# First norm in one row operation with the residual on ScalarE, and 64-row products of the delta stage in two row groups

### What is the reference?

```python
h = _layernorm(x)                       # eps 1e-05; xc below is this row-normed x
# _L0_attn_ref(resid=h, ...), cut:
x = resid * lax.rsqrt(jnp.mean(resid * resid, -1, keepdims=True) + EPS) * norm_w
xe = x @ in_w.T                         # then a causal convolution over 4 tokens and silu: xs
delta = jax.nn.softplus(xs @ wd1.T @ wd2.T + wd2_b)     # wd1: 64 x 256, wd2: 256 x 64
Bm = xs @ wb.T
Cm = xs @ wc.T
# the scan over the tokens gives y; the kernel keeps X = x + h and adds y's projection later
return resid + y
```

### What was edited?

In the first norm the rows are written in one operation, with the product of the two inverse roots (`rr`, multiplied on GpSimd) as scale; `xc` and GpSimd's addition are gone. VectorE makes two small tables for each part, `more` = 1 + rstd and `less` = -mean * rstd, and ScalarE, after it has moved a transposed chunk, writes `X * more + less` back to `X`, one operation for each tile. In the delta stage the narrow product has its 64 outputs twice, in partitions 0 to 63 and 64 to 127, and the two halves of the wide product read one copy each, so that they stand in different row groups of TensorE. VectorE clamps the next chunk before it takes the maximum of this one.

```diff
@@ -119,14 +119,14 @@
         sem = sem_maker(nc, ctx, tag)
         sb = lambda name, shape, dt=F32: ctx.enter_context(nc.sbuf_tensor(f"{tag}_{name}", shape, dt))
         stat, vchain, var_ready, rstd_ready = sem("stat"), sem("vchain"), sem("var_ready"), sem("rstd_ready")
-        rows_ready, turned, evac, kept, centred = sem("rows_ready"), sem("turned"), sem("evac"), sem("kept"), sem("centred")
-        square_ready, rr_ready = sem("square_ready"), sem("rr_ready")
+        rows_ready, turned, evac, scales = sem("rows_ready"), sem("turned"), sem("evac"), sem("scales")
+        square_ready, rooted, rr_ready = sem("square_ready"), sem("rooted"), sem("rr_ready")
         R = 4
         PARTS = 4
         PT = NT // PARTS
         st = sb("st", [P, NT, 6])
         a, b, mean, var, rstd, rr = (sb(n, [P, NT]) for n in ("a", "b", "mean", "var", "rstd", "rr"))
-        xc = sb("xc", [P, R, TPC, D])
+        more, less = (sb(n, [P, NT]) for n in ("more", "less"))
         xr = sb("xr", [P, R, TPC, D])
 
         rows = lambda c: g.rows[:, c * TPC:(c + 1) * TPC, :] if keep else xr[:, c % R]
@@ -167,6 +167,8 @@
                     ch.link(ve.tensor_tensor(b[:, h], rstd[:, h], rstd[:, h], ALU.mult))
                     ch.link(ve.tensor_tensor(b[:, h], b[:, h], var[:, h], ALU.mult))
                     ve.tensor_scalar(b[:, h], b[:, h], EPS, None, ALU.add).then_inc(square_ready, 1)
+                    ve.tensor_scalar(more[:, h], rstd[:, h], 1.0, None, ALU.add)
+                    ve.scalar_tensor_tensor(less[:, h], mean[:, h], -1.0, rstd[:, h], ALU.mult, ALU.mult).then_inc(scales, 1)
 
                 def normalise(part):
                     for c in range(part * PT // TPC, (part + 1) * PT // TPC):
@@ -176,19 +178,12 @@
 
                         if c >= R and not keep:
                             ve.wait_ge(turned, c - R + 1)
-                            if rms:
-                                ve.wait_ge(kept, c - R + 1)
+                        scale = rr if rms else rstd
                         for j in range(TPC):
                             t = c * TPC + j
-                            ins = ve.tensor_scalar((xc[:, k] if rms else rows(c))[:, j, :], g.X[:, t, :], mean[:, t:t + 1], rstd[:, t:t + 1],
+                            ins = ve.tensor_scalar(rows(c)[:, j, :], g.X[:, t, :], mean[:, t:t + 1], scale[:, t:t + 1],
                                                    ALU.subtract, ALU.mult)
-                        if not rms:
-                            ins.then_inc(rows_ready, 1)
-                        else:
-                            ins.then_inc(centred, 1)
-                            ve.wait_ge(centred, c + 1)
-                            over = rr[:, c * TPC:(c + 1) * TPC].rearrange("p (a o) -> p a o", o=1).broadcast_to([P, TPC, D])
-                            ve.tensor_tensor(rows(c), xc[:, k], over, ALU.mult).then_inc(rows_ready, 1)
+                        ins.then_inc(rows_ready, 1)
 
 
                 steps = (moments, square, normalise) if rms else (moments, normalise)
@@ -207,15 +202,11 @@
                 def root_of_square(part):
                     h = slice(part * PT, (part + 1) * PT)
                     pool.wait_ge(square_ready, part + 1)
-                    pool.tensor_tensor(rr[:, h], b[:, h], g.neghalf[:, h], ALU.pow).then_inc(rr_ready, 1)
-
-                def add_residual(part):
-                    for c in range(part * PT // TPC, (part + 1) * PT // TPC):
-                        tiles = slice(c * TPC, (c + 1) * TPC)
-                        pool.wait_ge(centred, c + 1)
-                        pool.tensor_tensor(g.X[:, tiles, :], g.X[:, tiles, :], xc[:, c % R], ALU.add).then_inc(kept, 1)
-
-                steps = (root, root_of_square, add_residual) if rms else (root,)
+                    pool.tensor_tensor(b[:, h], b[:, h], g.neghalf[:, h], ALU.pow).then_inc(rooted, 1)
+                    pool.wait_ge(rooted, part + 1)
+                    pool.tensor_tensor(rr[:, h], b[:, h], rstd[:, h], ALU.mult).then_inc(rr_ready, 1)
+
+                steps = (root, root_of_square) if rms else (root,)
                 for k in range(PARTS + len(steps) - 1):
                     for lag, step in enumerate(steps):
                         if 0 <= k - lag < PARTS:
@@ -247,6 +238,11 @@
                     out = place(c) if place else g.xT[:, c * CH:(c + 1) * CH]
                     src = g.bank[c % R] if place is None else g.bank[c % R].rearrange("p (b s) -> p b s", s=S)
                     act.activation(out, src, ACT.Identity, scale=gain if gain is not None else 1.0).then_inc(evac, 1)
+                    if rms:
+                        if c % (PT // TPC) == 0:
+                            act.wait_ge(scales, c // (PT // TPC) + 1)
+                        for t in range(c * TPC, (c + 1) * TPC):
+                            act.activation(g.X[:, t, :], g.X[:, t, :], ACT.Identity, scale=more[:, t:t + 1], bias=less[:, t:t + 1])
                     if keep:
                         act.dma_start(by_token(g.rows_dram, c), rows(c)).then_inc(keep, 16)
 
@@ -346,7 +342,7 @@
 
         with ExitStack() as c2:
             sem2 = sem_maker(nc, c2, "dl")
-            t1 = c2.enter_context(nc.sbuf_tensor("dl_t1", [DD, 2, CH], F32))
+            t1 = c2.enter_context(nc.sbuf_tensor("dl_t1", [H * DD, 2, CH], F32))
             xb = c2.enter_context(nc.sbuf_tensor("dl_xb", [P, 2, H, CH], F32))
             lg = c2.enter_context(nc.sbuf_tensor("dl_lg", [P, 2, H, CH], F32))
             res = c2.enter_context(nc.sbuf_tensor("dl_res", [P, 2, CH], F32))
@@ -363,7 +359,7 @@
                     def narrow(c, r):
                         pe.wait_ge(d1c, c + 1)
                         for h in range(H):
-                            ins = pe.matmul(bank_1[r][0:DD, :], g.w("wd1T")[:, h * DD:(h + 1) * DD], xs[:, h, bass.ts(c, CH)],
+                            ins = pe.matmul(bank_1[r], g.w("wd1T")[:, h * P:(h + 1) * P], xs[:, h, bass.ts(c, CH)],
                                             start=(h == 0), stop=(h == H - 1))
                         ins.then_inc(d1, 1)
 
@@ -371,7 +367,8 @@
                         pe.wait_ge(d1c, c + 3)
                         pe.wait_ge(dl, c + 1)
                         for h in range(H):
-                            ins = pe.matmul(bank_2[r][h], g.w("wd2T")[0:DD, h * P:(h + 1) * P], t1[:, r, :], start=True, stop=True)
+                            rows = slice(h * DD, (h + 1) * DD)
+                            ins = pe.matmul(bank_2[r][h], g.w("wd2T")[rows, :], t1[rows, r, :], start=True, stop=True)
                         ins.then_inc(d2, 1)
                         if not last:
                             narrow(c + 1, 1 - r)
@@ -392,7 +389,7 @@
                     def take(c, r):
                         act.wait_ge(d1, c + 1)
                         act.wait_ge(d2, c + 1)
-                        act.activation(t1[:, r, :], bank_1[r][0:DD, :], ACT.Copy).then_inc(d1c, 1)
+                        act.activation(t1[:, r, :], bank_1[r], ACT.Copy).then_inc(d1c, 1)
 
                     def step(c, r, last):
                         if not last:
@@ -410,12 +407,14 @@
                     ve.sem_inc(rest, 2)
                     ve.sem_inc(dl, 2)
 
-                    def step(c, r, last):
-                        cs = bass.ts(c, CH)
+                    def clamp(c, r):
                         ve.wait_ge(d2, c + 3)
                         for h in range(H):
                             ins = ve.tensor_scalar(xb[:, r, h, :], bank_2[r][h], g.w("wd2_b")[:, h:h + 1], 40.0, ALU.add, ALU.min)
                         ins.then_inc(clampd, 1)
+
+                    def step(c, r, last):
+                        cs = bass.ts(c, CH)
                         ve.wait_ge(bc, c + 1)
 
                         alone(ve)
@@ -423,6 +422,8 @@
                         ve.wait_ge(high, c + 1)
                         ve.wait_ge(split, c * SPLITS + SPLITS)
                         ve.tensor_tensor(res[:, r], bank_bc[r], parts[:, cs], ALU.subtract).then_inc(rest, 1)
+                        if not last:
+                            clamp(c + 1, 1 - r)
                         ve.wait_ge(ln_, c + 1)
 
                         for h in range(H):
@@ -430,6 +431,7 @@
                                                           lg[:, r, h, :], ALU.add, ALU.max)
                         ins.then_inc(dl, 1)
 
+                    clamp(0, 0)
                     paired(ve, step)
 
                 @block.gpsimd
@@ -2254,8 +2256,8 @@
 
 def layout():
     H = E0 // P
-    items = [("ident", P), ("norm_w", 1), ("inT", E0), ("skipT", E0), ("convc", H * KC), ("conv_b", H), ("wd1T", H * DD),
-             ("wd2T", E0), ("wd2_b", H), ("wbcT", H * P), ("A_log", H * NS), ("W_D", H), ("outT", H * D),
+    items = [("ident", P), ("norm_w", 1), ("inT", E0), ("skipT", E0), ("convc", H * KC), ("conv_b", H), ("wd1T", H * P),
```

(5 more changed lines are left out.)

### What did one profiled run look like?

How to read it: one execution, slowest core, us unless ns; L and a number is a source line. 1 busy time by engine, 2 the same in 40 slices (tenths; PEclk the granted TensorE clock), 3 DMA queues, 4 the chain that set the end, 5 groups by cost and what they waited for, 6 DMA issues and landing times. The chain is left out here.

```text
span 1715.8 us, 24682 instructions
## 1 busy us (share of the span) xinstructions
PE 1219.2 (71%) x6454; PEld 734.7 (43%) x6477; DVE 1181.3 (69%) x2488; ACT 713.7 (42%) x1687; POOL 847.4 (49%) x750
## 2 busy tenths in 40 slices
PE   2696888887888857887559927999998357512762
PEld 1132222222222424565536615887876134411541
DVE  7769999999999555665543355666664977676322
ACT  2546555655565325665113314555664034100320
POOL 6037888988898335664147612233332720101772
PEclk9798999999999968999569957799996679555996
DMA  4000000000000030000511210000000020200114
GB/s 141 15 1 0 1 0 0 0 0 0 0 0 0 0 118 2 1 0 1 209 28 50 46 54 1 2 0 0 0 1 2 0 49 0 99 0 3 53 50 119
DMA packets 37422, 44.84 MB, mean 26 GB/s; under 512 B 3986, under 2 KB 33042, under 8 KB 36210
## 3 DMA queue, kind: packets, MB, share of 16 engines
q1 hardware_dynamic: 23602, 29.05, 5.3%
q0 software_dynamic: 5312, 10.89, 2.7%
q10 hardware_dynamic: 8448, 4.20, 0.8%
HBM read 30.42 MB, written 13.70 MB: 26 GB/s over the span
## 5 line engine op out<-in xcount | busy, mean ns | idle before, releaser
L608 POOL TENSOR_TENSOR rec_hc<-rec_hst,rec_cb 128x1024 f32<-128x1024 f32 x128 | 301.7, 2357 | 59.3 <-DVE rec_hst L563 58.8
L563 DVE TENSOR_TENSOR_SCAN rec_hst<-ps,rec_u 128x1024 f32<-128x1024 f32 x128 | 291.7, 2279 | 0.3 <-POOL rec_u L599 0.3
L500 PE MATMUL ps<-rec_hc,wts 128*128 128x512 f32 x512 | 268.2, 649 | 16.7 <-DVE scan_xs L570 13.7
L519 ACT ACTIVATE ps<-scan_delta,scan_negA 128x504 f32 x256 | 164.9, 676 | 173.4 <-DVE rec_hst L563 173.3
L1170 PE MATMUL ps<-lstm_h,wts 128*128 (+1 forms) x1024 | 149.7, 296 | 10.2 <-DVE lstm_h L1358 9.8
L1170 PEld LDWEIGHTS ps<-lstm_h,wts 128*128 128x128 f32 x1024 | 140.7, 211 | 25.2 <-issue 14.0
L500 PEld LDWEIGHTS ps<-rec_hc,wts 128*128 128x128 f32 x512 | 95.5, 203 | 121.1 <-issue 82.9
L205 POOL TENSOR_TENSOR n_rstd<-n_a,neghalf 128x8 f32<-128x8 f32 x24 | 40.9, 1704 | 194.9 <-DVE n_a L161 194.9
L550 DVE TENSOR_TENSOR rec_u<-rec_dx,ps 128x768 f32<-128x768 f32 (+1 forms) x128 | 123.1, 962 | 4.1 <-PE ps L486 1.9
L1117 POOL TENSOR_TENSOR rw_raw<-rw_kept,rw_xz 128x128 f32<-128x128 f32 (+1 forms) x80 | 32.0, 400 | 177.4 <-DVE rw_xz L1351 177.4
L233 PE MATMUL ps<-wts,n_xr 128*128 128x128 f32 x128 | 34.3, 435 | 102.9 <-DVE n_xr L183 73.2
(11 more groups left out here) (368 smaller groups left out, 2884.4 us busy)
## 6 DMA issues: line engine op xcount, KB each, us to landing
sw_w<-in_w SPq DMA_DIRECT2D x2, 2048.0 KB
wts<-in_packed SPq DMA_DIRECT2D x1, 2484.0 KB, 11.3
X<-in_x SPq DMA_DIRECT2D x4, 512.0 KB, 5.7
ctxT<-in_ctxT SPq DMA_DIRECT2D x1, 2048.0 KB, 9.4
results<-zero SPq DMA_DIRECT2D x8, 256.0 KB, 7.1
sw_b<-in_b SPq DMA_DIRECT2D x1, 2048.0 KB
rows<-sw_rows ACTq DMA_DIRECT2D x8, 256.0 KB, 7.5
sw_rows<-results SPq DMA_DIRECT2D x8, 256.0 KB, 4.5
```

The costliest lines, as they stand in the source:

```text
L500: ins = pe.matmul(bank_y[h], g.ident, hc[:, n % LR, h * CH:(h + 1) * CH], start=(n == 0), stop=(n == NS - 1))
L519: ins = act.activation(later(dec[n % SR][:, h, :]), later(delta[:, h, bass.ts(c, CH)]), ACT.Exp, scale=negA[:, h * NS + n:h * NS + n + 1])
L563: ve.tensor_tensor_scan(hst[:, n % LR, :], dec[n % SR].rearrange("p h t -> p (h t)"), u[:, n % LR, :], 0.0, ALU.mult, ALU.add).then_inc(hr ...
L608: pool.tensor_tensor(three(hc[:, n % LR, :]), three(hst[:, n % LR, :]), over_h(cb[:, n % LR, :]), ALU.mult).then_inc(hcready, 1)
```

### How long did it take before?

| | |
|---|---|
| median of 3 runs | 1712.75 us (1709.34 to 1718.46) |
| profiled execution | 1717.12 us, span 1715.8 us |
| busy in the span | PE 1219.2 us, DVE 1181.3, ACT 713.7, POOL 847.4 |
| 0 to 39.65 us (first norm) | PE 8.92 us, DVE 31.69, ACT 6.78, POOL 25.74; granted TensorE clock 1.00 |
| 39.65 to 74 us (projection) | PE 21.74 us, DVE 29.87, ACT 21.01; clock 0.85 |
| 74 to 110 us (delta, first part) | PE 32.22 us, DVE 16.57, ACT 13.62, POOL 7.14; clock 0.81 |
| 110 to 560 us (end of delta, then the scan) | PE 364.87 us, DVE 437.06, ACT 257.64, POOL 378.48; clock 0.93 |

### What was predicted before the run?

It took VectorE to pace the first norm and TensorE to bound the delta stage; the scan would not change. Savings of 5 + 7 = 12 us from 1712.75 gave 1700.7, predicted as 1701 us, between 1694 and 1708.

### What happened to the run time?

The kernel now needs 0.66% less time.

The changed kernel takes 1704.85 us (median of 19 runs, 1698.14 to 1708.12), the kernel before 1712.75 us (median of 19 runs beside them, 1705.96 to 1723.66). The ratio is 0.9934, 95% interval 0.9918 to 0.9950: 0.66% faster, which is 11.3 us of 1712.75 (8.6 to 14.0). The runs of the kernel before scatter over 18 us, and so the medians are only 7.9 us apart and the means, 1714.5 and 1703.9, 10.6 us. The two profiled executions have spans of 1715.8 and 1700.6 us; that these differ by 15.2 us is partly the chance of one execution, as the experiments show.

A forecast was written before the change was run, and what follows sets the result against it.

The forecast's parts named there:

- the delta stage's 7 us: Delta stage, TensorE never idle: 6.8 us from overlap plus perhaps 1 at the tail, less 0.5, about 7 us saved.
- new waits: Delta stage: an allowance of 0.5 us taken off the saving.
- Row groups: Delta stage: the wide product's halves overlap fully, about 0.85 us off each 5.68 us period, 8 x 0.85 = 6.8 us.
- the sixteen passes in 0.69 us: Evidence for overlap: sixteen 256-column passes take 0.69 us, where four 512-column ones in one row group take 1.98.
- The tail: Delta stage's end: the earlier clamp shortens it by perhaps 1 us.
- The clamp: Delta stage: clamping earlier keeps VectorE from becoming the bound and shortens the tail by perhaps 1 us.
- The norm: First norm: ends at 34.4 instead of 39.36 us, including 1.5 us waiting for the last roots; about 5 us saved.
- Its tile operation: First norm, ScalarE: 0.32 us for 128 columns, so 1.97 us a chunk with the move and 15.8 for eight.
- The way to a slower kernel: Delta stage: shorter bursts hold TensorE at half speed for six chunks, about 9 us each, near 1728 us; slower given 0.06.
- The granted clock of 0.81: Delta stage: its first part runs at 0.81 of TensorE's clock, cited for the slower case.

The follow-up runs named there:

- the second profile of the kernel before: The kernel before, unedited, profiled again: one run of 1710.91 us, norm 34.39 us, delta stage 53.20 us.
- the first profile: The kernel before, unedited, in its original profiled execution: span 1715.8 us, norm 34.38 us, delta stage 56.86 us.

### Why was the prediction right?

The kernel became 0.66% faster (ratio 0.9934, 0.9918 to 0.9950), 11.3 us by the ratio, where 12 were forecast. The main cause is the delta stage, 53.20 to 46.63 us, where TensorE is the bound and two 64-row products now run side by side in two row groups; the rest is the first norm, 34.39 to 29.81 us. Together 6.57 + 4.58 = 11.15 us. Each part has a gain of its own: with the norm put back the kernel took 0.9941 of the old time (0.9907 to 0.9975), with the delta stage put back 0.9968 (0.9943 to 0.9992). The sizes of the parts are better read from the stages, since these intervals are wide.

That the delta stage's 7 us came so close is in part luck. The forecast took 6.8 us from the row groups and 1 us from the stage's end, less 0.5 for new waits. Measured, the row groups gave 0.85 us in seven periods, 6.0 us, and the stage's end gave nothing; about 1 us (seven times 0.15) came from a term that the forecast did not have.

- **Row groups.** The prediction gave 0.85 us of a period to the two halves running side by side. With both halves back in one row group and all else as changed, the period was 5.54 us instead of 4.69: 0.85 us. So the mechanism is shown, but the forecast's evidence for it was weaker than it said: the sixteen passes in 0.69 us that it leaned on are 32 rows by 64 columns and write both halves of the output partitions, so column groups share in them. Nor does it say how a full overlap makes 0.85; half of the product's 1.91 us would be 0.95.
- **What it missed in the period.** The period fell by 1.00 us, from 5.69. The other 0.15 us come from the narrow product, for which the prediction had no term. At 64 outputs its shape on TensorE (128 rows by 64 columns) differed from that of the product behind it; at 128 they are the same. With the narrow product at 128 outputs and the wide one still in one row group, the period was 5.54 us. "TensorEngine Tiling (Array Packing)" of the Trainium skill says under Tiling Modes that a switch of the tiling mode drains the engine. The period with one such switch fewer is 0.15 us shorter, which agrees; that it is a drain which costs this no run shows.
- **The tail.** The prediction let the earlier clamp shorten the stage's end by 1 us. It did not: from the last wide product to the scan's table load it was 8.87 us before and 9.25 after. The end hangs on VectorE and GpSimd, which split the last two chunks of B and C and have the same work to do. The 0.38 us more come with the changed norm, by an idle of GpSimd whose cause is open: with the norm put back alone it was 8.88.
- **The clamp.** That it keeps VectorE from becoming the bound was right in kind. With the clamp put back the chain of clamp, Exp, Ln, maximum and next clamp takes 5.04 us against the 4.69 that TensorE now needs, and the stage is 2.1 us longer. Without the row groups it should give nothing in a period, since 5.04 is under 5.54; a kernel with that change alone was not run.
- **The norm.** It was forecast at 5 us and gave 4.6. The mechanism held: without the second row product and the additions the rows are out sooner, and ScalarE became the bound. Its tile operation was mis-sized. The forecast took 0.32 us, from operations of 32 and 512 columns; they follow one another after 0.38 us, and with the move a chunk costs 2.11 us and not 1.97. Eight chunks make that 1.1 us; ScalarE's first move came 0.4 us earlier than forecast, counted from the norm's first operation, and it waited 1.1 us instead of 1.5. "ScalarE: Activation LUTs" of the Trainium skill, under What ACT_TABLE_LOAD costs, charges about 93 ns for each per-partition pointer operand, of which this operation has two; by its figures an estimate is 186 + 2 x 93 + 107 - 93 = 386 ns from one to the next. The trace agrees, with 384 ns. In a kernel that leaves these operations out the norm took 23.65 us instead of 29.81.
- **The clock.** The way to a slower kernel, shorter bursts at half speed, did not come about: the stage's granted clock was 0.94, against 0.95 in the second profile of the kernel before. (Its price was also summed low: ten of twelve passes of a 5.68 us period at twice the time are 9.5 us and not 9, which puts that case near 1730 us.) The granted clock of 0.81 that it was argued from did not come back: over the same 36 us of the stage the second profile has 0.91. In the first profile the clock was low through the first chunk and a half, and the stage took 56.86 us; in the second 53.20. So the first profiles of the two kernels show 10.2 us for the delta stage, where 6.6 are the change's.

The spans of the first profiles of the two kernels differ by 15.2 us, 4 us more than the two stages give. Besides those 3.7 us, later stages vary: over eight profiles the scan took 440.3 to 443.2 us and the stretch from the cross attention to the end of the recurrent layers 685.0 to 693.6 us, in no order that follows the changes.

Whole runs of one kernel vary with TensorE's mean granted clock. Of the 25 runs of the kernel before that stand beside the experiments, the fastest took 1705.48 us at 0.844 and the slowest 1724.71 at 0.833; a line through all of them falls by about 12 us for each 0.01. The kernels with the norm put back, the delta stage put back and one row group ran at a mean of 0.840 to 0.841, those 25 runs at 0.839. By that line, an estimate, 1 to 3 us of each of these three kernels' gain go with the clock, which may be why their ratios give more than their stages do. What sets the clock of a run was not tried.

### What carries over to other kernels?

Where TensorE bounds a stage with products 64 rows deep, a copy of the moving rows in the other 64 partitions can let two of them run at once, as it did here. The copy cost nothing, because the product that makes them had idle output columns and ScalarE moves 128 partitions in the time of 64 (0.60 and 0.59 us). Before TensorE's work is shortened, work out the loop of the engines behind it in program order, since that is the next bound, here 5.04 us, and a reordering that did nothing before may be needed then. When a helper engine's work is moved to one that looks idle, count its operations at their measured price: small ones can cost far more than their columns, as here four of 128 columns took 1.64 us and one of 512 columns 0.69. And profile the kernel before twice ahead of comparing a stage: here one of its two profiles was 3.7 us longer in a stage where the change was worth 6.6.

### What was not expected of the hardware?

- Two f32 products 64 rows deep, two passes of 512 columns each, took 1.06 us to the next product in two row groups and 1.91 in one. The two passes of the first did not hold up the second's, although they were issued one after another.
- Neighbouring products of different shape cost TensorE 0.15 us; widening the smaller product to the neighbour's shape was faster than leaving its columns idle.
- Four row operations of VectorE (128 columns each) took 1.06 to 1.11 us without GpSimd's additions of 512 columns beside them and 2.06 to 2.17 with one. The delay was all in one of the four, 1.29 to 1.41 us instead of 0.34, which ended 0.1 us after the addition: by this it waited for the addition's end, and the four were not slowed throughout.
